# Retention with the decay applied after the transpose, sums by halving on GpSimd, and inverse roots in batches of four groups

## The diff under test

The decay is laid out by key and multiplied by VectorE where ScalarE copied the transposed weights out of PSUM. The sums over the keys are made by GpSimd in three halvings and ended by a short reduction on VectorE. The mean over a head is taken out of the value weights, and the mean over the channels out of all six weights that x meets, once ahead of the loop; x is scaled by a product with a scaled identity. The mixed values are not divided by the sum, which enters the variance through `eps * total^2`; the inverse roots are made on VectorE for four groups at a time. The class token's part of four images is gathered, transposed once and mixed by four products at the end of a group. The final product with the gate and the head norm go to GpSimd. `xt` and `v_pair` have three buffers, `p_y` two, `swish` a ring of ten, and the loops are written out.

```diff
-                    wait(act, s["mixed"], (g - 1) * G)
+                    wait(act, s["mixed"], (g - 2) * G)        # keep_v, into v_pair[g % 3]
...
+                def scaled_identity(p):
+                    wait(dve, s["x_turned"], (p - PARTS + 1) * NB)
+                    nc.vector.tensor_tensor(diag[p % PARTS][:], bc(ident_cls[:], 1, PART), bc(st["rstd"][:, p * PART:(p + 1) * PART], 2, C), ALU.mult).then_inc(s["diag_made"], 1)
...
+                def fade(g, j):
+                    dve.wait_ge(s["p_turned"], n + 1)
+                    wait(dve, s["mixed"], n - 1)
+                    last = nc.vector.tensor_tensor(pt[n % 2][:], turned_p[:, 0:HP, :], decay[:], ALU.mult)
+                    if j == G - 1:
+                        last = nc.vector.tensor_tensor(pt_cls[:], bc(turned_p[:, HP, :], 1, G), decay_cls[:], ALU.mult)
+                def keep_v_cls(g):
+                    nc.vector.tensor_tensor(v_cls[g % 2][:], cls_values, own[:], ALU.mult).then_inc(s["v_cls_ready"], 1)
+                def variance(g):
+                    nc.vector.tensor_reduce(tot[:], part[g % 2][:], X, ALU.add).then_inc(s["totalled"], 1)
+                    nc.vector.tensor_reduce(ss[:], sq[:], X, ALU.add).then_inc(s["squares_added"], 1)
+                def head_roots(q):
+                    inverse_root(nc, dve, rs[q % 2][:]..., ve[q % 2][:]..., root[:], s["root_steps"], q * ROOT)
...
-                ticks(dve, NG, [
-                    (3, shift(0)), (4, total(3)), (2, rotate_q), (5, center),
-                    (3, shift(1)), (3, total(0)), (2, rotate_k), (5, variance), (7, statistics),
-                    (3, shift(2)), (6, affine), (3, total(1)), (0, norm),
-                    (3, shift(3)), (6, add), (2, keep_v_cls), (2, gate), (3, total(2)), (5, head_norm), (4, divide)])
+                for t in range(NG + LAST + 1):                # LAST = 10
+                    if t % NB == 0 and t // NB + 1 < B // PART:
+                        scaled_identity(t // NB + 1)
+                    run(shift, t - 2, 0); run(rotate_q, t - 1); run(fade, t - 3, 1); run(variance, t - 4)
+                    run(shift, t - 2, 1); run(rotate_k, t - 1); run(fade, t - 3, 2)
+                    run(shift, t - 2, 2); run(statistics, early(t - 9)); run(fade, t - 3, 3)
+                    if t % NB == NB - 1 and 4 <= t < NG + 4:
+                        head_roots(t // NB - 1)
+                    run(shift, t - 2, 3); run(add, early(t - 8)); ...
+                    run(fade, t - 2, 0); run(keep_v_cls, t - 2); run(gate, t - 1)
...
+                def head_norm(g):                             # GpSimd from here
+                    nc.gpsimd.tensor_tensor(yh[g % 2][:], y[g % YB][:], bc(rs[g // NB % 2][:, g % NB, :], 2, DH), ALU.mult)
+                def total(g):
+                    nc.gpsimd.tensor_copy(p_cls..., ends)     # 65 x 32
+                    nc.gpsimd.tensor_tensor(half..., keys[:, :, :, 0:32], keys[:, :, :, 32:NP], ALU.add)   # 65 x 1024
+                def total_rest(g):
+                    nc.gpsimd.tensor_copy(r[:, :, 8]..., p_cls...)
+                    nc.gpsimd.tensor_tensor(quarter[:], half[:, :, 0:16], half[:, :, 16:32], ALU.add)
+                    nc.gpsimd.tensor_tensor(r[:, :, 0:8], quarter[:, :, 0:8], quarter[:, :, 8:16], ALU.add)
+                def with_eps(g):                              # three products or sums of 65 x 32
+                    ...
+                def gated(g):
+                    nc.gpsimd.tensor_tensor(u[g % 2][:], u1[g % 2][:], swish[:, g % SW, :], ALU.mult)
-                ticks(pool, NG, [(3, fade(3)), (1, add_q), (2, fade(0)), (1, add_k), (4, power(0)), (2, fade(1)), (4, power(1)), (2, fade(2))])
+                for t in range(NG + LAST):
+                    run(head_norm, t - 8); run(add_q, t - 1); run(total, t - 3); run(gated, t - 8)
+                    run(add_k, t - 1); run(with_eps, t - 4); run(total_rest, t - 3)
...
+                for t in range(NG + LAST):                    # ScalarE
+                    run(square, t - 4); run(keep_y, t - 4); run(exponent, t - 2, 0); run(scale_y, t - 8)
+                    run(exponent, t - 2, 1); run(mask_k, t - 1, 0); run(exponent, t - 2, 2)
+                    run(keep_v, t - 1); run(gate_tanh, t - 1); run(mask_k, t - 1, 1)
+                    run(exponent, t - 2, 3); run(keep_x, t)
...
+                def turn_p(g, j):                             # TensorE
+                    for i in range(HP):
+                        last = nc.tensor.transpose(turned_p[:, i, :], ex[g % 2][:, j, i, 1:2 * S - 1], ident[0:S, 0:S])
+                    if j == 0:
+                        for i in range(G):
+                            last = nc.tensor.matmul(cls_values[32 * i:32 * i + 32, :], bc(xt[g % 3][:, i, 0], 1, 32), wt["wv1"], start=True, stop=True)
+                    if j == G - 1:
+                        last = nc.tensor.transpose(turned_p[:, HP, :], p_cls[g % 2][:].rearrange("p a b -> p (a b)"), ident[0:S, 0:S])
+                def mix(g, j):
+                    for i in range(HP):
+                        last = nc.tensor.matmul(out[:, c:c + 2 * DH], pt[n % 2][:, i, :], v_pair[g % 3][:, j, i, :], start=j == 0 and i == 0, stop=False)
+                    if j == G - 1:
+                        for i in range(G):
+                            last = nc.tensor.matmul(out[:, i * D:(i + 1) * D], pt_cls[:, i, :], v_cls[g % 2][:], start=False, stop=i == G - 1)
+                def turn_x(g):
+                    wait(pe, s["added"], g - 7)
+                    for j in range(G):
+                        last = nc.tensor.matmul(pm0[:, j * C:(j + 1) * C], h[:, b0, :], diag[g // NB % PARTS][:, b0 % PART, :], start=True, stop=True)
-                ticks(pe, NG, [
-                    (2, score(0)), (1, make_q), (3, turn_p(1)), (3, mix(0)), (5, turn_y),
-                    (2, score(1)), (1, make_k), (3, turn_p(2)), (3, mix(1)),
-                    (2, score(2)), (1, make_v), (3, turn_p(3)), (3, mix(2)), (5, out),
-                    (2, score(3)), (2, turn_p(0)), (3, mix(3)), (0, turn_x)])
+                for t in range(NG + LAST):
+                    run(score, t - 2, 0); run(make_q, t - 1); run(turn_p, t - 3, 1); run(mix, t - 3, 0); run(turn_y, t - 8); ...
+                    run(score, t - 2, 1); run(make_k, t - 1); run(turn_p, t - 3, 2); run(mix, t - 3, 1)
+                    run(score, t - 2, 2); run(make_v, t - 1); run(turn_p, t - 3, 3); run(mix, t - 3, 2); run(out, early(t - 8))
+                    run(score, t - 2, 3); run(turn_p, t - 2, 0); run(mix, t - 3, 3); run(turn_x, t if t > 0 else -1)
```

More of the change, by code:

```diff
@@ L878, in retention @@
     h, ident = st["h"], st["ident"]
+    PART, PARTS = 16, 3
+    NB = PART // G
+    YB, SW = 6, 10
+    HP = NH // 2
+    C = S + 1
+    WC = G * C
+    ROOT = 11
     with ExitStack() as ctx:
         m = Mem(nc, ctx)
[L881 to L884, removed]
+        names = ("wq1", "wq1_turn", "wk1", "wk1_turn", "wv1", "wg1")
+        raw = m.sb("t_raw", [D, len(names), D])
+        wc, wo = m.sb("t_wc", [D, len(names), D]), m.sb("t_wo", [D, D])
+        wt = {n: wc[:, i, :] for i, n in enumerate(names)}
+        v_mean, cmat = m.sb("t_vmean", [D, NH]), m.sb("t_cmat", [D, D])
+        tabs = {n: m.sb(n, [D, C]) for n in ("cos_q", "sin_q", "cos_k", "sin_k")}
+        ident_cls = m.sb("t_ident", [S, C])
+        decay, decay_cls = m.sb("t_decay", [2 * NP, HP, S]), m.sb("t_decay_cls", [128, G, S])
+        own = m.sb("t_own", [128, D])
@@ L885, in retention @@
         mask, gnw, gnb = m.sb("head_mask", [D, 2]), m.sb("gnw", [D, 1]), m.sb("gnb", [D, 1])
-        xn = [m.sb(f"t_xn{i}", [S, G, D]) for i in range(2)]
-        xt = [m.sb(f"t_xt{i}", [D, W]) for i in range(2)]
-        qc, qs, kc, ks, kt = (m.sb(f"t_{n}", [D, W]) for n in ("qc", "qs", "kc", "ks", "kt"))
+        diag = [m.sb(f"t_diag{i}", [S, PART, C]) for i in range(PARTS)]
+        xt = [m.sb(f"t_xt{i}", [D, G, C]) for i in range(3)]
+        qc, qs = m.sb("t_qc", [D, W]), m.sb("t_qs", [D, W])
@@ L889, in retention @@
+        kc, ks, kt = (m.sb(f"t_{n}", [D, G, C]) for n in ("kc", "ks", "kt"))
         qt = [m.sb(f"t_qt{i}", [D, W]) for i in range(2)]
         km = [m.sb(f"t_km{i}", [D, G, NH, S]) for i in range(2)]
-        v_pair = [m.sb(f"t_vpair{i}", [2 * NP, G, NH // 2, 2 * DH]) for i in range(2)]
-        v_cls = [m.sb(f"t_vcls{i}", [NH, G, D]) for i in range(2)]
-        own = m.sb("t_own", [NH, D])
+        v_pair = [m.sb(f"t_vpair{i}", [2 * NP, G, HP, 2 * DH]) for i in range(3)]
+        v_cls = [m.sb(f"t_vcls{i}", [128, D]) for i in range(2)]
@@ L894, in retention @@
         th = m.sb("t_th", [D, W])
[L895 to L908, removed]
+        swish = m.sb("t_swish", [D, SW, W])
@@ new lines, in retention @@
+        neg = [m.sb(f"t_neg{i}", [S, 2, HP]) for i in range(2)]
+        lg = [m.sb(f"t_lg{i}", [S, 2, HP, S]) for i in range(2)]
+        ex = [m.sb(f"t_ex{i}", [S, G, HP, 2 * S]) for i in range(2)]
```

(167 more changed lines are left out.)

323 lines of the change are left out of this document (156 added, 167 removed).

## The program it belongs to

```python
# _xpos(x, downscale): x * cos + rot(x) * sin, rot swaps neighbouring channels, tables scaled
b, s, _ = X.shape                          # 128, 65; 8 heads of 16 channels
gammas = 1.0 - jnp.exp(jnp.linspace(math.log(1.0 / 32), math.log(1.0 / 128), H)).astype(jnp.float32)
n = jnp.arange(s)
Dmat = gammas[:, None, None] ** jnp.abs(n[:, None] - n[None, :]).astype(jnp.float32)
Q = _xpos(jnp.einsum('bsd,hde->bhse', X, W_Q), False)
K = _xpos(jnp.einsum('bsd,hde->bhse', X, W_K), True)
V = jnp.einsum('bsd,hde->bhse', X, W_V)
scores = jnp.einsum('bhse,bhte->bhst', Q, K)
p = jax.nn.softmax(scores, axis=-1) * Dmat[None]
Y = jnp.einsum('bhst,bhte->bhse', p, V)
Y = jnp.moveaxis(Y, 1, 2).reshape(b, s, H * DH)
Yg = Y.reshape(-1, H, DH)
mu = Yg.mean(axis=-1, keepdims=True)
var = Yg.var(axis=-1, keepdims=True)
Yn = ((Yg - mu) * jax.lax.rsqrt(var + 1e-05)).reshape(-1, H * DH)
Yn = (Yn * gn_weight + gn_bias).reshape(b, s, H * DH)
G = X @ W_G
swish = G * jax.nn.sigmoid(G)
return swish * Yn @ W_O
```

## The kernel as it stood

| | |
|---|---|
| time, median of 3 runs | 1792.46 us (1780.37 to 1798.4) |
| the profiled execution | 1780.21 us |
| span of the profile | 1778.4 us |
| TensorE busy over the span | 1587.9 us (89%) |
| VectorE busy | 1413.5 us (79%) |
| ScalarE busy | 993.6 us (56%) |
| GpSimd busy | 850.1 us (48%) |
| mean granted TensorE clock | 0.909 |

### Its profile

One profiled execution on the slowest core, in us unless ns is written; L12 is line 12 of the kernel. 1 busy time (PEld: TensorE's weight loads), 2 busy tenths in 40 slices (PEclk: granted clock), 3 DMA queues, 4 the chain that ended last, 5 costly groups with the idle time before them and its releaser, 6 DMA issues. The chain is left out here.

```text
span 1778.4 us, 29912 instructions
## 1 busy us (share of the span) xinstructions
PE 1587.9 (89%) x9750; PEld 1206.9 (68%) x9750; DVE 1413.5 (79%) x2605; ACT 993.6 (56%) x2094; POOL 850.1 (48%) x768
## 2 busy tenths in 40 slices
PE   6999978886989968998998989988587999999998
PEld 5777757775884755655665566566476877777777
DVE  6888868886763777999999999998555888887786
ACT  5766635552323426455555555555133878788786
POOL 0000001113760015777677776777540776666675
PEclk9999989996659979999999998998595999999999
DMA  9998820002440000000000000000011544444542
GB/s 352 337 340 331 330 81 1 1 2 65 100 104 24 1 18 1 1 1 0 0 0 0 0 0 0 0 0 1 11 38 35 113 100 98 100 93 93 108 95 49
DMA packets 68772, 134.47 MB, mean 76 GB/s; under 512 B 26594, under 2 KB 39411, under 8 KB 62396
## 3 DMA queue, kind: packets, MB, share of 16 engines
q1 hardware_dynamic: 68668, 133.15, 25.6%
HBM read 124.31 MB, written 8.82 MB: 75 GB/s over the span
## 5 line engine op out<-in xcount | busy, mean ns | idle before, releaser
L1524 POOL TENSOR_TENSOR n_hsp<-n_hs,n_hsp 128x512 fp32r<-128x512 f32 (+1 forms) x204 | 276.7, 1359 | 162.1 <-ACT n_hsp L1587 156.0
L1543 DVE TENSOR_TENSOR n_hs<-n_ph,n_gate 128x512 f32<-128x512 f32 (+1 forms) x272 | 175.8, 660 | 84.0 <-ACT n_ph L1581 77.2
L1607 PE MATMUL n_ph<-n_xs,n_w 128*128 128x512 f32 (+1 forms) x816 | 232.2, 394 | 5.7 <-DMA n_b<-in_b2m 4.5
L1607 PE MATMUL n_py<-n_hsp,n_w 128*128 128x512 f32 (+1 forms) x816 | 226.2, 386 | 0.3 <-POOL n_hsp L1524 0.2
L412 POOL TENSOR_TENSOR a_pr<-a_ex,a_inv 65x260 f32<-65x260 f32 x32 | 19.7, 616 | 387.0 <-DVE a_inv L395 387.0
L1581 ACT ACTIVATE n_ph<-n_ph,n_b 128x512 f32<-128x512 f32 (+1 forms) x272 | 174.5, 642 | 52.5 <-PE n_ph L1607 51.8
L1056 POOL TENSOR_TENSOR t_pd<-t_ex,decay 65x512 f32<-65x512 f32 x128 | 191.2, 1494 | 21.8 <-ACT t_ex L1113 21.8
L1067 POOL TENSOR_TENSOR t_rs<-t_ve,minus_half 65x16 f32<-65x16 f32 x64 | 187.6, 2932 | 21.6 <-DVE t_ve L1006 21.2
L145 DVE TENSOR_TENSOR tok_xl<-tok_x,tok_xh 128x2560 fp32r<-128x2560 f32 (+2 forms) x80 | 171.7, 2180 | 24.2 <-ACT tok_xh L139 24.2
L1607 PEld LDWEIGHTS n_ph<-n_xs,n_w 128*128 128x128 f32 x816 | 149.6, 192 | 47.0 <-DVE n_hs L1543 13.4
L1587 ACT CAST n_hsp<-n_hs 128x512 fp32r<-128x512 f32 (+1 forms) x272 | 162.0, 596 | 25.2 <-DVE n_hs L1543 23.4
(11 more groups left out here) (219 smaller groups left out, 3503.9 us busy)
## 6 DMA issues: line engine op xcount, KB each, us to landing
tok_x<-in_patches SPq DMA_DIRECT2D x48, 1280.0 KB, 5.9
n_gate<-gates_by_expert SPq DMA_DIRECT2D x60, 512.0 KB, 4.8
tok_x<-in_patches SPq DMA_DIRECT2D x16, 768.0 KB, 5.2
weighted_rows<-r_woh SPq DMA_DIRECT2D x16, 260.0 KB, 3.5
selt<-weighted_rows SPq DMA_DIRECT2D x16, 260.0 KB, 3.2
out<-n_ho SPq DMA_DIRECT2D x32, 130.0 KB
n_gate<-gates_by_expert SPq DMA_DIRECT2D x8, 320.0 KB, 5.2
r_idxb<-chosen_rows SPq DMA_DIRECT2D x16, 130.0 KB
```

Source lines behind the costliest of these rows:

```text
L1524: nc.gpsimd.tensor_tensor(hsp[n % HB][1][:, c], hs[n % HS][:, c], hsp[n % HB][0][:, c], ALU.subtract).then_inc(low_by_pool, 1)
L1543: nc.vector.tensor_tensor(hs[n % HS][:, c], p_h[n % 4][:, c], gate[e // 2][:, e % 2, c], ALU.mult).then_inc(scaled, 1)
L1607: ins = nc.tensor.matmul(out, w[i], x[j], start=first and i + j == 0, stop=last and i == 1)
```

## A guess before measuring

VectorE was taken as the bound before (17.5 of 18.8 us a group) and TensorE after, at 16.4 us. 32 times 2.4, or 77 us, less about 7 us gave 70 us off: 1722 us, range 1688 to 1760.

## Timing with the edit

New time over old: 0.9318, so faster.

| | before | after |
|---|---|---|
| time, median | 1789.10 us (4 runs, 1780.37 to 1798.40) | 1667.12 us (4 runs, 1666.97 to 1667.40) |
| span of the profiled execution | 1778.4 us | 1665.2 us |
| TensorE busy | 1587.9 us (89%) | 1496.9 us (90%) |
| VectorE busy | 1413.5 us (79%) | 1256.8 us (75%) |
| GpSimd busy | 850.1 us (48%) | 678.6 us (41%) |

The kernel became faster: the ratio is 0.9318, with a 95% interval of 0.9268 to 0.9368, or 122 us by the medians. The prediction of 1722 us, with a range down to 1688 us, took too little off. (The kernel before varied between 1780.37 and 1808.85 us over all its executions here, with a mean granted clock between 0.909 and 0.891, and the profiled one was its quickest; so differences of spans against it come out smaller than those of medians, and both are given where it matters.)

The account below looks back on a forecast made before the run.

Parts of the forecast that it names:

- VectorE set the pace and ends near 12.5 us: Retention stage: VectorE, busy 17.5 of 18.8 us a group, was the bound and would fall to near 12.5 us.
- TensorE sets the pace after: Retention stage: with VectorE relieved, TensorE, close behind at 17.1 us a group, should become the bound.
- the other side: Retention: GpSimd's halving sums and deeper chain delay keys and gated product; group 18.8 us, kernel 1807 us; slower given 0.05.
- halving sums: GpSimd in retention: they replace its decay and powers at about the same size, staying below the pace.
- TensorE's 16.4 us a group: Retention stage: TensorE's 17.1 us a group less 0.7 us gives the new group time, 2.4 us less.
- 0.7 us for pipeline ends: TensorE in retention: its 17.1 us a group include pipeline ends before waits, for which 0.7 us is taken off.
- the small transposes and the turn of x: TensorE in retention: three transposes saved a group, 0.2 us each, about paid back by turning x with an fp32 product.
- the wait before x is turned: TensorE in retention: 1.0 us a group idle for the residual addition should go, as class products stand between.
- setup and drain: Ends of the retention stage: weight centring, more loads and a longer drain cost about 7 us.

## Review

### Why the time fell by 122 us and the prediction took off only 70

**The main cause.** VectorE lost work (busy 17.5 to 12.5 us a group of four images) and TensorE's list of steps lost work beside it (17.1 to 14.1 us), and it took both. In the kernel before, with VectorE's work alone cut to 12.9 us a group, the span came from 1778.4 to 1732.4 us only (medians 1789.10 and 1729.72 us). In the changed kernel, with TensorE's list alone brought back near its old form, the span went from 1665.2 to 1729.0 us (medians 1667.12 and 1733.16 us). These are the two halves of one path: 46 and 64 us of the 113 us of span, or 59 and 66 us by the medians. Of TensorE's half, 45 us of span come from one placement: with a class-token value product put back between the value products of each image, the kernel took 1716.19 us. TensorE's relief without VectorE's was not run. That it would bring little is argued from VectorE's 17.5 busy us of 18.8 before.

**Right: VectorE set the pace and ends near 12.5 us.** It was busy for 12.5 us a group. When one reduction per image (2.7 us a group) was added to it in the changed kernel, the time rose to 1713.82 us, so it is still close behind TensorE.

**Right for three groups of four: TensorE sets the pace after.** In an ordinary group it is busy for 13.63 of 14.26 us, with one wait of 0.51 us for VectorE, which is busy for 11.24 us. In the fourth, VectorE is busy for 15.14 of 17.10 us and TensorE waits, as told below. GpSimd did not hold TensorE back through the keys or the gated products, the way in which the time was to end on the other side: no wait of TensorE's between 800 and 1100 us was put down to it. Its halving sums were not of about the same size as what they replaced: its busy time fell from 14.1 to 8.5 us a group.

**Wrong, the step that failed: TensorE's 16.4 us a group.** The prediction took its 17.1 us, subtracted 0.7 us for pipeline ends, and let only the small transposes and the turn of x change. Those two did about cancel (busy 0.9 to 0.2 us and 0.4 to 1.1 us a group). But it treated the class token's products as moved and not as cheaper. Values and class values went from 2.73 to 1.38 us a group, from start to start, with the same 24 records. Two effects were shown. With a class product between, four value records take 0.37 us to the next step; sixteen in a row take 1.03 us, or 0.26 us for four. And four class products to four different blocks of 32 rows take 0.35 us, where alternating with the values each takes 0.31 us; written to the same rows they took 0.99 us, though that alone moved the kernel only to 1675.9 us. The four class products of the mixing, start to start, went from 1.4 us (0.33 to 0.36 us each at 938.19, 942.17, 948.52 and 951.55 us) to 1.2 us in one stretch (911.58 to 912.76 us). Mixing and transposes put back as well brought the kernel from 1716.19 to 1733.16 us. The 0.7 us for pipeline ends came from no row, and it too was small: with VectorE relieved, the old list ran at the full clock in 16.8 us with 0.95 us of waiting, which is 15.9 us, or 1.2 us under 17.1. The new list takes 14.26 less 0.51, about 13.75 us.

**Mis-sized in the other direction: the wait before x is turned.** The prediction had 1.0 us a group go away, as class products now stand in front of that step. In three groups of four it went, and the reason given is borne out: with the class products put back to their old places in the changed kernel, TensorE waited there in every group (27.7 us in 17 waits). In the fourth VectorE makes the roots of four groups in one stretch, 923.34 to 927.66 us, ahead of the last maximum and the residual addition, and TensorE waits for that addition:

```profile
923.34 0.64 DVE L290 TENSOR_SCALAR t_root<-t_ve 65x128 int32<-65x128 int32 x1
924.01 0.76 DVE L291 TENSOR_SCALAR t_rs<-t_root 65x128 int32<-65x128 int32 x1
...
927.37 0.29 DVE L295 SCALAR_TENSOR_TENSOR t_rs<-t_root,t_rs 65x128 f32<-65x128 f32 x1
927.70 0.69 DVE L1003 TENSOR_REDUCE t_neg<-t_ps 65x8 f32<-65x520 f32 x1
...
929.04 0.67 DVE L1055 TENSOR_TENSOR h<-h,t_pm 65x512 f32<-65x512 f32 x1
```
```profile
912.76 1.08 PE L1315 MATMUL t_pm<-t_diag,h 65*128 65x66 f32 x8
...
929.86 1.08 PE L1315 MATMUL t_pm<-t_diag,h 65*128 65x66 f32 x8 [2.96 <-DVE h L1055]
930.78 1.04 PE L1237 MATMUL t_ps<-t_km,t_qt 128*65 128x260 f32 x4
...
935.03 1.94 PE L1237 MATMUL t_ps<-t_km,t_qt 128*65 128x260 f32 x4
```

That group takes 17.10 us in place of 14.26. The next one takes 16.85 us here and 15.3 to 15.5 us behind the other waits, as the granted clock falls for a part of it (1.94 us for scores that take 1.04). So the average is 15.3 us, 1.1 us above the ordinary group, and the wait came down from 1.0 to 0.8 us a group (14.9 us in 5 waits between 800 and 1100 us) but did not go. About 1 us of the 4.3 us of roots comes only where GpSimd works beside them: their first two instructions take 0.64 and 0.76 us while it is at its halving sums (922.61 to 924.68 us), and 0.22 us each in the drain at 1150.93 us, where it is idle. I read this from the trace; spreading or moving the roots was not tried.

**Mis-sized: setup and drain.** Forecast as 7 us more, they became 14 us shorter: 3 us ahead of the first group, 11 us behind the last turn of x, where two PSUM tiles in turn take the last groups and VectorE has less to do. Which of these counts was not tested.

In all, the forecast of 2.4 us a group and 7 us of extra ends became 3.2 us a group over the whole stage (3.5 us in its middle) and 14 us less at the ends by the spans; the medians differ by some 9 us more, because the profiled execution of before was its quickest.

**The clock.** It does not explain the gain. Groups at a granted clock of 1.00 take 18.53 us before and 14.26 us after, and what the lower level adds, 0.3 us a group before (20.0 in place of 18.5 us in every sixth) and about 0.4 us after, is nearly the same.

**Left open.** Regrouping the value products in the kernel before (values first, then the class values to four blocks of rows), with VectorE's work cut, gave no time (1738.70 against 1729.72 us), though its list was 1.4 us a group shorter at the full clock, as the granted clock fell from 0.98 to 0.88. The third buffer for the values was not tested alone.

### What to carry to other kernels

When the engine that sets the pace is relieved, the next one's own list is the new bound, so price that list step by step, from start to start in the timeline and not by summed or mean durations: the same 24 records took 2.73 us mixed and 1.38 us sorted. Keep small products of one width together and send them to different blocks of 32 output rows; where TensorE set the pace this was worth 49 us of 1716, most of it from keeping them together and out from between the wider ones. A batch that is cheap on average, such as 4.3 us of roots every fourth group, still stands whole in front of whatever the other engine waits for in that group, so place it behind that step or spread it.

### What was not expected of the hardware

- Two kernels that differ only in the order and the output rows of 12 products a group, both with TensorE busy for 93% of 800 to 1100 us and no wait of TensorE's above 1.0 us there, had a granted clock of 0.98 and 0.88 in that stretch, and over the whole span 0.917 to 0.921 and 0.890 to 0.894 in four executions each. The denser list had the lower clock. Nothing in the rows read here tells why. The Trainium skill, page "TensorE: Matmul & The Clock Gate", section "What's actually happening", has the clock follow how busy TensorE has been recently; over these 300 us the two traces are equally busy, so that does not tell them apart.
- A class product of 8 columns between value products of 64 columns takes 0.31 us to the next start and stretches four value records from 0.26 to 0.37 us, though the records' own mean length moves little (298 ns against 279 ns).
- Two VectorE instructions of 65x128 take 0.64 and 0.76 us beside GpSimd's sums over 65x512 and 65x256, and 0.22 us each in the same kernel where GpSimd is idle, while the instructions of the roots behind them take 0.29 us in both places.
